# Layer 0's attention: products with V of two steps, and the sums between them, in one run of TensorE at every second step

## The diff under test

The product with V of two steps and the sums that follow them now run back to back on TensorE, at every second step; before, the product of one step ran between its two scores, and the sums after the second. The pairs that a DMA adds have other numbers, the sum of a unit is closed one step later, and the pairs' DMAs have four semaphores instead of two.

```diff
-    DEFER, LAST_UNIT = 3, HEADS // 4 * NQ - 1
-    PAIRS_ADDED, LAST_PAIRS_ADDED, LAST_SUMMED = ((1, 2), (5, 6), (9, 10), (12, 13)), ((1, 2), (3, 4), (5, 6), (7, 8), (9, 10)), (12, 13, 14, 15)
+    DEFER, LAST_UNIT = 4, HEADS // 4 * NQ - 1
+    PAIRS_ADDED, LAST_PAIRS_ADDED, LAST_SUMMED = ((0, 1), (4, 5), (8, 9), (12, 13)), ((0, 1), (2, 3), (4, 5), (6, 7), (8, 9)), (12, 13, 14, 15)
...
-        pv_done, pool_done, pair_done = ph.sem("pv_done"), ph.sem("pool_done"), [ph.sem(f"pair_done{b}") for b in range(2)]
+        pv_done, pool_done, pair_done = ph.sem("pv_done"), ph.sem("pool_done"), [ph.sem(f"pair_done{b}") for b in range(4)]
...
             n = plan.pair_count[s]
-            eng.wait_ge(pair_done[n % 2], 16 * ((n + 1) // 2))
+            eng.wait_ge(pair_done[n % 4], 16 * ((n + 3) // 4))
...
                     pool.wait_ge(pv_done, plan.pe_count(s))
-                    pool.dma_start(prob[s % NP][:], prob[plan.pair[s] % NP][:], accum_op=ALU.add).then_inc(pair_done[plan.pair_count[s] % 2], 16)
+                    pool.dma_start(prob[s % NP][:], prob[plan.pair[s] % NP][:], accum_op=ALU.add).then_inc(pair_done[plan.pair_count[s] % 4], 16)
...
-                    if s >= LAG:
-                        values(s - LAG)
+                    if s > LAG and s % 2:
+                        for m in (s - LAG - 1, s - LAG):
+                            values(m)
+                            sums(m)
                     scores(s, 1)
                     for n in plan.tops_after[s, 1]:
                         top_product(n)
-                    if s >= LAG:
-                        sums(s - LAG)
```

## The program it belongs to

```python
q, k, v = proj(Wq, bq), proj(Wk, bk), proj(Wv, bv)      # [1, 16, 2048, 32]
q = q * cos + rotate_half(q) * sin
k = k * cos + rotate_half(k) * sin
scores = jnp.einsum('bhqd,bhkd->bhqk', q, k) * scale
probs = jax.nn.softmax(scores, axis=-1)
ctx = jnp.einsum('bhqk,bhkd->bhqd', probs, v)
```

## Baseline

| | us |
|---|---|
| median of 3 runs | 2845.23 (2842.13 to 2848.63) |
| profiled execution, its own time | 2838.34 |
| profiled execution, its span | 2836.5 |
| TensorE matmul busy | 2476.9 (87%) |
| VectorE busy | 1749.0 (62%) |
| GpSimd busy | 1643.3 (58%) |
| ScalarE busy | 1189.7 (42%) |
| L369 GpSimd, sum of exponentials, 155 of 4.653 each | 721.2 |
| L615 ScalarE, exponentials, 512 of 1.026 each | 523.0 |
| `at_prob<-at_prob`, 65 DMAs of 1 MB, issue to landing (median) | 7.4 |

### Profiler output for the unedited kernel

One profiled execution on the slowest core, in us unless ns is written; L12 is line 12 of the kernel. 1 busy time (PEld: TensorE's weight loads), 2 busy tenths in 40 slices (PEclk: granted clock), 3 DMA queues, 4 the chain that ended last, 5 costly groups with the idle time before them and its releaser, 6 DMA issues. The chain is left out here.

```text
span 2836.5 us, 42643 instructions
## 1 busy us (share of the span) xinstructions
PE 2476.9 (87%) x16082; PEld 1272.7 (45%) x16082; DVE 1749.0 (62%) x2631; ACT 1189.7 (42%) x1557; POOL 1643.3 (58%) x711
## 2 busy tenths in 40 slices
PE   8899999999999999695999999995665788888888
PEld 3344444444444443254777777773332222222234
DVE  5777777666677764088444444443434887787557
ACT  1105555555555555342233333332111355566633
POOL 1007989888999899620456665553014367457743
PEclk9999999999999999898999999997787799999998
DMA  6523345344443434552899999996311000000032
GB/s 220 194 65 75 82 90 123 83 90 108 112 94 79 97 84 88 122 169 77 230 257 243 250 245 241 246 249 156 116 49 37 27 5 9 20 16 5 9 102 88
DMA packets 160680, 330.07 MB, mean 116 GB/s; under 512 B 19728, under 2 KB 72592, under 8 KB 151056
## 3 DMA queue, kind: packets, MB, share of 16 engines
q0 software_dynamic: 39696, 145.77, 24.2%
q1 hardware_dynamic: 120832, 182.17, 19.9%
HBM read 180.30 MB, written 79.17 MB: 91 GB/s over the span
## 5 line engine op out<-in xcount | busy, mean ns | idle before, releaser
L677 DVE TENSOR_REDUCE at_top<-at_pair 128x2 f32<-128x1024 f32 x512 | 622.3, 1220 | 268.9 <-PE at_pair L511 268.8
L369 POOL TENSOR_TENSOR at_acc<-at_acc,at_prob 128x2048 f32<-128x2048 f32 x155 | 721.2, 4653 | 99.9 <-DMA at_prob<-at_prob 74.4
L615 ACT ACTIVATE at_prob<-at_pair 128x1024 f32<-128x1024 f32 x512 | 523.0, 1026 | 487.6 <-PE at_pair L533 469.4
L533 PE MATMUL at_pair<-at_q,at_k 64*128 64x512 f32 x2048 | 415.4, 485 | 0.0
L1005 DVE TENSOR_REDUCE at_top<-at_pair 128x2 f32<-128x1024 f32 (+3 forms) x320 | 329.6, 1059 | 114.2 <-PE at_pair L895 58.2
L981 ACT ACTIVATE at_prob<-at_pair 128x1024 f32<-128x1024 f32 (+3 forms) x320 | 281.2, 896 | 215.3 <-PE at_pair L882 113.4
L511 PE MATMUL at_pair<-at_k,at_q 64*128 64x512 f32 x2048 | 342.6, 416 | 11.8 <-issue 8.2
L1609 PE MATMUL ex_ps_g<-ex_xeT,ex_gu 128*128 128x256 f32 x1536 | 344.4, 381 | 0.0
L1579 POOL DMA_INDIRECT mid_x2sum<-ex_y,ex_to x128 | 206.5, 1613 | 210.5 <-issue 167.1
L1609 PEld LDWEIGHTS ex_ps_g<-ex_xeT,ex_gu 128*128 128x128 f32 x1536 | 288.8, 191 | 37.1
L547 PE MATMUL at_ps_v<-at_prob,v 128*32 128x512 f32 x2048 | 272.8, 605 | 2.4 <-ACT at_both L621 2.4
(11 more groups left out here) (239 smaller groups left out, 3246.3 us busy)
## 6 DMA issues: line engine op xcount, KB each, us to landing
at_prob<-at_prob POOLq DMA_DIRECT2D x65, 1024.0 KB, 7.4
ex_gu<-in_gate_up SPq DMA_DIRECT2D x64, 768.0 KB, 6.2
mid_qk<-at_k SPq DMA_DIRECT2D x64, 256.0 KB
ex_dn<-in_down SPq DMA_DIRECT2D x64, 256.0 KB, 4.3
at_k<-mid_qk SPq DMA_DIRECT2D x8, 1024.0 KB, 9.3
at_q<-mid_qk SPq DMA_DIRECT2D x32, 256.0 KB, 6.4
at_q<-mid_qk SPq DMA_DIRECT2D x128, 64.0 KB, 5.5
mid_ctx<-at_ctx SPq DMA_DIRECT2D x32, 256.0 KB, 2.3
```

What stands on the lines that cost most here:

```text
L369: pool.tensor_tensor(acc[u % 2][:], acc[u % 2][:], prob[s % NP][:], ALU.add).then_inc(pool_done, 1)
L533: mm = pe.matmul(to[:, r, :], k[g % 2][p][at, kt * P:(kt + 1) * P], q[u % 3][p][o][at, :], start=False, stop=(o == 1))
L615: act.activation(prob[s % NP][:, 2 * p:2 * p + 2, :], bank("score", 2 * s + p)[:], ACT.Exp, scale=D ** -0.5).then_inc(exp_done, 1)
L677: dve.reduce_max(top[u % 2][:, 2 * p:2 * p + 2, j, part], bank("top", n)[:], AX).then_inc(top_done, 1)
```

## A guess before measuring

The prediction took GpSimd's adds and DMA waits, with TensorE nearly full, to bound the loop. Added waits of 37 us, less perhaps 6 us, gave about 31 us more: 2876 us, range 2850 to 2893 us.

## On the chip

New time over old: 1.0066, so slower.

| | before | after |
|---|---|---|
| median, us | 2845.5 (2842.13 to 2848.63, 4 runs) | 2863.26 (2853.04 to 2868.86, 4 runs) |
| profiled execution, its own time, us | 2838.34 | 2853.04 |
| profiled execution, its span, us | 2836.5 | 2851.3 |
| first instruction of the phase behind this attention (L1269, GpSimd), us | 1195.01 | 1215.27 |
| `at_prob<-at_prob` DMAs, issue to landing, median us | 7.4 | 7.0 |

The change made the kernel slower: ratio 1.0066, 95% interval 1.0044 to 1.0089. In the two profiled executions the attention ends 20.3 us later. Their spans differ by 14.8 us, so the attention has all of the loss; the phases behind it ran 5.5 us shorter in this execution, which was not looked into.

What follows compares the result with a forecast made beforehand.

Steps and rivals of the forecast that it cites:

- GpSimd sets the pace, with TensorE close behind: In the attention loop: GpSimd's adds run without gaps but DMA waits, 60.63 us a unit; TensorE is busy 292.65 of 300 us.
- The new numbers leave one add between issue and use of every pair, so GpSimd waits more: On GpSimd: the last pair's DMA drops from two adds between issue and use to one, so all four pairs wait 1.93 us.
- 2.5 us more wait a unit, 37 us in all: GpSimd's waits for the pairs' DMAs: from about 5.2 to 7.7 us a unit, over some 15 units.
- the 31 us of the sum: Whole kernel: 37 us of added GpSimd waits, less perhaps 6 us taken back, makes about 31 us more.
- The first units' slack and the later close take 6 us back: At the attention's first units and the close one step later: perhaps 6 us of the added waits are recovered.
- Fewer switches between scores and products save a tenth of a microsecond each: On TensorE: half the switches between scores and products go, saving perhaps a tenth of a microsecond each.
- On the other side, 2821 us, if TensorE alone decided: Rival: GpSimd's lag fits the eight probability buffers, fewer switches win back TensorE's idle time, 24 us; chance of faster 0.08.

## Afterwards

### Why the prediction was right, and what it mis-sized

The main cause is the order of GpSimd's work that the new numbering of the pairs brings: GpSimd sets the pace of this attention, and it now waits longer for the DMAs that add one step's exponentials onto another's, above all for the last one of each unit, which went from 0.2 to 2.5 us. The numbering alone, put into the kernel before, made it slower by the ratio 1.006 (2866.99 us beside 2849.46 us); the whole change made it slower by 1.0066 (2863.26 us); and the change with the old numbering was faster than the kernel before, 2820.09 us beside 2849.46 us.

- *GpSimd sets the pace, with TensorE close behind.* Right. Before the change GpSimd's timeline has no idle time of weight but the waits for DMAs. Without the pairs' DMAs (the first step of each pair was then left out of the sum) the kernel before took 2823.85 us against 2849.46 us, and GpSimd waited for the exponentials. TensorE was closer behind than it looked: a unit took 61.11 us before, and 60.69 us without the DMAs, where TensorE set the pace.
- *The new numbers leave one add between issue and use of every pair, so GpSimd waits more.* Right in kind. The wait for the pairs' DMAs rose from 62.7 to 82.5 us between 400 and 1200 us, and the last pair, whose DMA had been waited for hardly at all, waited 1.49 us in one unit and 3.03 us in another. When the DMAs were only issued a step earlier in GpSimd's program, with the numbering kept, these waits vanished and the time was 2831.93 us, against 2841.81 us of the kernel before.
- *2.5 us more wait a unit, 37 us in all.* This is the term that was mis-sized. The waits rose by 1.3 us a unit and the unit by 1.35 us, from 61.11 to 62.46 us; the kernel took 17.8 us more instead of the 31 us of the sum. About half of the error lies in the waits before: 5.2 us in the sum, which took them from one unit, 5.8 us as a mean over thirteen (0.5 us of it for ScalarE's exponentials). The other half lies in the waits after: 7.7 us in the sum, 7.1 us measured. There the sum gave all four pairs the full wait of 1.93 us and took the context as unchanged. But the product of the context now stands behind the add that follows the second pair's issue, so it fills that wait: it ran 1.55 us at 562.41 us of the profile after, and 0.45 us of waiting was left. On average the second pair's wait fell from 2.1 to 0.5 us. In the kernel before the context stood ahead of that issue (context at 858.62 us, issue at 859.85 us). That the error is no larger is luck in part: the last pair waited 2.5 us and not 1.93 us, which made up for some of it. A wait isn't a constant: one unit had waits of 1.75, 0.45, 1.74 and 1.49 us, another 3.25, 2.19, 3.24 and 3.03 us.
- *The first units' slack and the later close take 6 us back.* Hardly seen. The first unit indeed did not grow, but the thirteen units behind it grew by 17.5 us and what follows by 2.9 us. What the later close would have to do with it was not shown: with the close left at its old step the numbering alone cost as much.
- *Fewer switches between scores and products save a tenth of a microsecond each.* The saving is there: where TensorE sets the pace two steps take 7.13 instead of 7.27 us from product to product, and two products in one run last 1.92 us, not twice 1.06 us. With half of the four switches gone, that is about 0.07 us a switch. The Trainium skill ("TensorEngine Tiling (Array Packing)", section "Key Properties") says that a change of the tiling mode drains TensorE. The products use 128 by 32 tiles and the scores 64 by 128, so the trace fits this, though it does not show the draining itself.
- *On the other side, 2821 us, if TensorE alone decided.* This did not happen with the new numbers. With the old ones the change took 2820.09 us, which comes close to the figure, but by two effects: TensorE's order, and the later close, which with the old numbers moves the context into the second pair's wait (from 2.1 to 0.6 us a unit). A unit took 59.44 us there, less than the 60.69 us that TensorE's old order needed without the DMAs, so the later close alone would hardly have done it. Without the pairs' DMAs the change was 30.9 us faster than the kernel before without them. With the new numbers the gain could not be used: the numbering alone and the whole change take about the same time.

What stays open: no run has the later close without TensorE's new order, so the shares of the two in the 29 us that the change with the old numbers gains are not measured. Of the 43.2 us between the two numberings, with TensorE's new order, the last pair's wait has most, 2.3 of 3.0 us a unit. Why a DMA of the same size lands after 6.8 us in one place and 11.5 us in another was not tried.

### What to carry to other kernels

When a change renumbers work for one engine's sake, write out the order that every other engine gets from those numbers, and look at what stands between the issue of a DMA and its use. If an engine shows no idle time but waits for its own DMAs, its adds and these waits are the loop's period, and each independent piece of work that can be put between issue and use is worth about its length, up to the wait: here a product of 1.3 us took 1.6 us off a wait of 2.1 us. A gain on a second engine that is nearly as full shows only once the first one has room: measure it with the first one relieved before judging it.

### What was not expected of the hardware

An add of GpSimd that started 0.6 us behind the issue of a pair's DMA, while the issue's own record of some 0.85 us still ran, took about 0.3 us longer: 4.8 to 4.9 us against 4.5 to 4.6 us elsewhere. It does not go by the DMA being on its way: in the kernel before, adds that started 0.93 and 0.99 us behind an issue (at 938.73 and 878.10 us) took 4.58 us, though these DMAs took 6.8 us or more to land. The context right behind such a longer add has a longer record too, 1.55 us against 1.27 to 1.31 us, but it begins 0.3 us before the add's record ends, so it is not shown to run longer. Why the add takes longer was not tried. The pairs' DMAs of 1 MB landed 6.8 to 11.5 us after issue in the changed kernel, with a median of 6.9 us from 400 to 1100 us.
